# A graph network's last LayerNorm: three output groups, scaling on two engines, six stores, and another order of z scalings

## The edit

The last three tiles become one group, so that there are three groups instead of four. Tiles 5, 6 and 9 are scaled by VectorE, the others by ScalarE; VectorE takes the statistics of tile 9 ahead of the group's moments, and scales tile 5 before it finishes the last group's factors. The output is stored in six stores of one or two tiles (twelve DMAs) instead of four of one to four tiles (eight DMAs). Ahead of that, ScalarE scales the second half of z tile 1 after the square root of the last batch variance, where it did so before it took the last z tile out of PSUM; TensorE's wait counts follow.

```diff
-        OUT_GROUPS = ((0, 3), (3, 7), (7, J - 1), (J - 1, J))
+        OUT_GROUPS = ((0, 3), (3, 7), (7, J))
+        SCALED_BY_ACT = (0, 1, 2, 3, 4, 7, 8)
+        SCALED_BY_DVE = (5, 6, 9)
+        STORES = ((0, 1), (1, 3), (3, 5), (5, 7), (7, 9), (9, J))
...
-            for lo, hi in OUT_GROUPS:
-                sp.wait_ge(out_ready, min(hi, J - 1))
-                if hi == J:
-                    sp.wait_ge(last_ready, 1)
+            for lo, hi in STORES:
+                sp.wait_ge(out_ready, sum(j < hi for j in SCALED_BY_ACT))
+                at_least(sp, last_ready, sum(j < hi for j in SCALED_BY_DVE))
                 for p, e in BANDS:
                     sp.dma_start(ov[p:e, lo:hi, :], x_f[p:e, lo:hi, :]).then_inc(stored, 16)
-            sp.wait_ge(stored, 16 * len(OUT_GROUPS) * len(BANDS))
+            sp.wait_ge(stored, 16 * len(STORES) * len(BANDS))
...
             batch_std(1)
-            norm_z(1, 1)
             take_z_tile(CH - 1, 3)
             norm_z(2, 0)
             batch_std(2)
+            norm_z(1, 1)
             norm_z(2, 1)
             norm_z(3, 1)
...
-                if hi < J:
-                    act.wait_ge(out_rstd, g + 1)
-                for j in range(lo, min(hi, J - 1)):
-                    final_tile(j)
+                act.wait_ge(out_rstd, g + 1)
+                for j in SCALED_BY_ACT:
+                    if lo <= j < hi:
+                        final_tile(j)
...
             finish_scale(1)
             out_stats(7)
+            out_stats(9)
             out_moments(2)
-            out_stats(9)
-            out_moments(3)
+
+            def scale_output(j):
+                source = x_f[:, j, :] if j in ADDED_BY_DVE else ps[0:P, OUT_BANKS[j], :]
+                dve.tensor_scalar(x_f[:, j, :], source, rstd[:, j:j + 1], mv[:, j, 0:1],
+                                  ALU.mult, ALU.add).then_inc(last_ready, 1)
+
+            dve.wait_ge(out_rstd, 2)
+            scale_output(5)
             finish_scale(2)
-            finish_scale(3)
+            scale_output(6)
             dve.wait_ge(out_rstd, len(OUT_GROUPS))
-            dve.tensor_scalar(x_f[:, J - 1, :], ps[0:P, OUT_BANKS[J - 1], :], rstd[:, J - 1:J], mv[:, J - 1, 0:1],
-                              ALU.mult, ALU.add).then_inc(last_ready, 1)
+            scale_output(9)
...
-                    pe.wait_ge(z_normed_act, 2 * t - 1 + (j >= HALF))
+                    pe.wait_ge(z_normed_act, t + 2 * (j >= HALF))
```

## The program it belongs to

```python
agg = segment_sum(x[src], dst, num_segments=1250)
h = agg + x                                   # x: 1250 x 512
h = relu(h @ W1 + b1) @ W2 + b2
mean, var = jnp.mean(h, axis=0), jnp.var(h, axis=0)
h = (h - mean) * rsqrt(var + 1e-5) * gamma + beta
x = _layernorm(x + (h + x), axis=-1)          # over the 512 features of a row
```

## Where the time went without the edit

| | |
|---|---|
| median of 3 runs | 624.03 us (623.33 to 624.09) |
| the profiled execution's own time | 624.67 us |
| its span in the trace | 622.9 us |
| mean granted TensorE clock | 0.951 |
| busy: TensorE, VectorE, ScalarE | 89%, 75%, 68% of the span |
| output written | 2.56 MB, ten tiles of 125 x 2 KB |

### Its profile

One profiled execution on the slowest core, in us unless ns is written; L12 is line 12 of the kernel. 1 busy time (PEld: TensorE's weight loads), 2 busy tenths in 40 slices (PEclk: granted clock), 3 DMA queues, 4 the chain that ended last, 5 costly groups with the idle time before them and its releaser, 6 DMA issues.

```text
span 622.9 us, 7963 instructions
## 1 busy us (share of the span) xinstructions
PE 551.6 (89%) x2819; PEld 463.8 (74%) x2819; DVE 466.5 (75%) x995; ACT 425.1 (68%) x655; POOL 7.1 (1%) x27
## 2 busy tenths in 40 slices
PE   5678675699999689999999999999999989999991
PEld 2446442589999568888778867777888889999991
DVE  6899889787877578898999799999789372203274
ACT  2388999667665987678776879997983274334354
POOL 1000000000000000000000000000000020000000
PEclk9777998699999879999999999999999999999996
DMA  8100000610000700000000220000002100000005
GB/s 236 8 2 1 1 1 2 239 66 2 1 0 1 279 26 0 1 0 1 2 0 2 81 88 1 1 0 2 2 0 68 46 22 1 2 1 2 0 1 164
DMA packets 12372, 21.04 MB, mean 34 GB/s; under 512 B 2492, under 2 KB 5734, under 8 KB 12331
## 3 DMA queue, kind: packets, MB, share of 16 engines
q1 hardware_dynamic: 12331, 20.51, 10.4%
HBM read 17.95 MB, written 2.56 MB: 33 GB/s over the span
## 4 chain that ended last, share of the span: by engine, by line
PE 66%; DVE 24%; ACT 6%; issue 2%; DMA 1%; ACTq 0%; SPq 0%; DVEq 0%
PE ps L1691 11%; PE ps L1693 11%; PE ps L1692 11%; DVE oh_key L1073 5%; PE ps L1726 4%; PE ps L1727 4%; PE ps L1651 3%; PE ps L1653 3%; PE ps L1652 3%; PE ps L1666 3%; PE ps L1739 3%; PE ps L1741 3%; PE ps L1740 3%; DVE oh_src L1066 3%; DVE covered L459 2%
## 5 line engine op out<-in xcount | busy, mean ns | idle before, releaser
L1691 PE MATMUL ps<-wh,bh 128*125 128x512 f32 x360 | 148.0, 411 | 10.0 <-DVE wl L1271 6.3
L1693 PE MATMUL ps<-wh,bl 128*125 128x512 f32 x360 | 143.5, 399 | 0.0
L1692 PE MATMUL ps<-wl,bh 128*125 128x512 f32 x360 | 143.2, 398 | 0.0
L1691 PEld LDWEIGHTS ps<-wh,bh 128*125 128x125 f32 x360 | 67.8, 188 | 27.0 <-DVE wl L1271 8.2
L1693 PEld LDWEIGHTS ps<-wh,bl 128*125 128x125 f32 x360 | 67.7, 188 | 17.3
L1692 PEld LDWEIGHTS ps<-wl,bh 128*125 128x125 f32 x360 | 67.8, 188 | 14.6
L1541 PE MATMUL ps<-oh_key,oh_src 125*128 125x230 f16 (+24 forms) x315 | 54.6, 289 | 23.5 <-ACT oh_src L693 14.7
L838 ACT ACTIVATE wh<-ps 128x512 fp32r<-128x512 f32 x46 | 27.5, 597 | 51.0 <-PE ps L1693 49.6
L1541 PEld LDWEIGHTS ps<-oh_key,oh_src 125*128 125x128 f16 x315 | 27.6, 109 | 42.2 <-DVE oh_key L1073 34.4
L1281 DVE TENSOR_TENSOR bl<-duo,bh 128x1250 fp32r<-128x1250 f32 x36 | 52.2, 1450 | 0.9 <-ACT bh L846 0.9
L1271 DVE TENSOR_TENSOR wl<-ps,wh 128x512 fp32r<-128x512 f32 x46 | 31.4, 683 | 26.4 <-ACT wh L838 26.2
(11 more groups left out here) (187 smaller groups left out, 1132.9 us busy)
## 6 DMA issues: line engine op xcount, KB each, us to landing
raw<-in_L_gnn_spline_w SPq DMA_DIRECT2D x5, 2048.0 KB, 8.5
x_f<-in_x SPq DMA_DIRECT2D x1, 2240.0 KB
base<-in_L_gnn_base_w SPq DMA_DIRECT2D x6, 256.0 KB, 9.2
w_st<-in_L_gnn_W SPq DMA_DIRECT2D x1, 1024.0 KB, 6.1
w1f<-in_L_gnn_W SPq DMA_DIRECT2D x1, 1024.0 KB, 5.2
w2f<-in_L_gnn_W SPq DMA_DIRECT2D x1, 1024.0 KB, 5.3
out<-x_f SPq DMA_DIRECT2D x1, 896.0 KB
out<-x_f SPq DMA_DIRECT2D x1, 672.0 KB
```

Of the source, the lines that this page charges most:

```text
L1691: pe.matmul(o, high, wh[q % 2][:, :], start=start, stop=False)
L1692: pe.matmul(o, high, wl[q % 2][:, :], start=False, stop=False)
L1693: last = pe.matmul(o, low, wh[q % 2][:, :], start=False, stop=stop)
```

## A guess before measuring

Bound by the VectorE chain with turns to ScalarE until outputs are scaled, then by draining stores. Stream 1.85 us earlier (0.5 us from z order), less 0.15 us, gives 1.7 us: 624.03 - 1.7 = 622.3 us, range 621.2 to 623.4.

## On the chip

New time over old: 0.9959, so close to no change.

The changed kernel took 621.26 us, the median of 7 runs (619.43 to 621.94), against 624.03 us before (7 runs, 623.3 to 624.47). The ratio is 0.9959 with a 95% interval of 0.9947 to 0.9972: between 1.7 and 3.3 us faster, 2.77 us by the medians.

The account below looks back on a forecast made before the run.

Parts of the forecast that it names:

- The limit: End of the kernel: draining tiles 3 to 9, 1.79 MB near 280 GB/s, sets the end by when that stream starts.
- The z order: Last z tile: its statistics no longer wait 0.55 us for ScalarE's copy, so all that follows comes 0.5 us earlier.
- The start of the stream: Output stores: the stream starts with tile 4 at 612.35 us instead of tile 6 at 614.21 us, 1.85 us earlier.
- The sharing of the scaling: Output scaling: VectorE takes 5, 6, 9, ScalarE 7, 8; done by about 615.0 us, 2.7 us earlier, so no gap.
- the term of 0.15 us: Output stores: twelve issues instead of eight cost some of the gain; 0.15 us taken off for the smaller stores.
- The rival of the issues: Output stores: eight issues at 0.93 us each end at 619.8 us as before; 624.2 us. Chance within 0.2%: 0.29.

## Afterwards

### Why the prediction was right, and which of its steps was not

The forecast was 622.3 us (621.2 to 623.4), that is 1.7 us faster. Measured were 621.26 us, 2.77 us faster than 624.03 us, with an interval of 1.7 to 3.3 us. The direction and the mechanism held. The size did not hold so well: the time lies 0.06 us inside the lower edge of the range, 1.07 us further down than forecast. 0.64 us of that is one wrong term (below), and 0.43 us is what the medians differ by beyond the part of the changed code; that the number still fell into the range is partly luck.

The main cause: the last 1.79 MB of the output leave in one unbroken stream of DMA traffic, which ends the kernel, and the change starts this stream 1.91 us earlier and lets it end 0.49 us sooner after its start. Counted from the start of the last matmul of the layer that makes z to the end of the span (the tail), it was 24.65 us before and 22.31 us after.

- **The limit.** The forecast said that draining the stores, and not the scaling of the last tile, sets the end. With the six stores alone put into the old kernel, the last tile was scaled as late as ever (19.5 us after that matmul), and the kernel took 622.15 us, its tail 1.63 us shorter than the old one's. With all of the change but stored in three large stores, the last tile was scaled 3.2 us earlier than in the old kernel, and the kernel took 623.90 us, like the old one, 624.01 us in those runs. With tiles 5 and 6 of the changed kernel not stored, the tail was 1.16 us shorter, and not the 1.86 us of two tiles, because the stream now ran dry for a moment ahead of tile 7: draining is the limit as long as each tile is scaled before its turn, and the tiles were not far ahead of it.
- **The z order.** The forecast took the wait of 0.55 us ahead of the last BatchNorm statistics as gained whole, 0.5 us, as TensorE and VectorE were both ready by then. With the old order put back into the changed kernel the wait of 0.55 us was back, the stream started 0.54 us later, and the kernel took 622.01 us; the tail was 0.69 us longer. 0.54 us of this is the step as forecast; the rest is a draining longer by 0.21 us, less 0.06 us between the last byte and the end, and no run ties it to the z order.
- **The start of the stream.** Forecast 1.85 us earlier (tile 4 instead of tile 6, and the z order), measured 1.91 us.
- **The sharing of the scaling.** The forecast described it as what keeps the stream from running dry. It wasn't needed: with the six stores alone, ScalarE scaling all but the last tile and the last two groups still apart, there was no gap either. Two kernels that differ in the sharing and the grouping of the last three tiles alone, both with six stores and the old z order, had tails of 23.00 and 23.02 us and medians of 622.01 and 622.15 us, though the last tile was scaled 2.7 us earlier in one of them. The stream takes nearly 1 us for each tile, and tiles arrived at that pace already.
- **The step that failed** is the term of 0.15 us that was taken off for the smaller stores, a guess for which the forecast had no row. The draining of tiles 3 to 9 did not get longer by that; it got shorter, from 6.99 to 6.50 us. With the six stores alone put into the old kernel it took 6.71 us, so 0.28 us of the 0.49 us goes with the stores. This part lies at the very end: the last 100 packets took 1.38 us in the old kernel, 1.02, 1.06 and 1.10 us in three kernels with the six stores, and 1.78 us with three stores. With only the last two stores of the changed kernel merged, they took 1.38 us and the draining 6.77 us. The other 0.21 us is the difference between kernels with the same six stores (6.71 us twice, 6.50 us in the changed one) and isn't settled. Why larger stores end more slowly is not shown either. Each store is two DMAs, 112 partitions and 13. The Trainium skill's page "DMA: Bandwidth & Descriptors", section "Why a DMA increments its semaphore by 16 and not by 1", says that such a DMA is split over the largest number of engines, at most 16, that divides its outer dimension. By that rule the 13-partition DMA uses 13 engines, and in a store of three tiles each of them has three packets to send while three engines have none. The trace agrees with the split: beside the 2 KB packets it has 29 packets under 512 B for each store in every kernel (116 with four stores, 174 with six, 87 with three, 145 with five), which is 16 + 13. But the split does not explain the slow end: with the last stores merged one packet was sent at a time in the last half microsecond, at a busy share of the 16 engines below two tenths, where 13 of them would be eight tenths. Which engine sends a packet no run here shows.
- **The rival of the issues** (twelve instead of eight, at 0.93 us each) did not come about. The eight issues for tiles 3 to 9 went from 611.27 to 616.81 us, 0.69 us each, and the last bytes came 1.8 us later. Nor does their length set the end: in the two kernels with tails of 23.00 and 23.02 us, three of the last four issues took 0.67 to 1.22 us in one, and none took over 0.45 us in the other, where each pair waited for its tiles to be scaled. In the changed kernel three of the last four took 0.64, 0.72 and 1.13 us. They are long where earlier stores are still draining, so this looks like an effect of the draining and not a cost.
- **What is left.** The changed code explains 2.34 us. The medians differ by 0.43 us more, which the interval covers. The two spans differ by 3.40 us, because the matmul that the tails are counted from began at 598.22 us in one and at 597.16 us in the other; in the seven traces of this study it began between 596.18 and 598.22 us, with the same work ahead of it. The granted clock of TensorE was 0.87, 0.93 and 0.95 in the first three stretches of 100 us before, and 0.88, 0.93 and 0.97 after; behind 300 us it was 1.00 in both, until that layer was done (1.00 is the level of 2.4 GHz, a mean below it has parts at 1.2 GHz). The mean clock of an execution goes with its time in the 30 runs of the old kernel that were taken beside the experiments: the ten at 0.955 or above had a median of 623.49 us, the twelve at 0.950 or below one of 624.76 us. The profiled executions had 0.951 before and 0.957 after. But in the changed kernel's seven runs no such order is seen, and the earliest start, 596.18 us, had the lowest clock in its first 100 us, 0.85. That the clock makes the 1.06 us was not shown.

Taken together: six stores 1.63 us, z order 0.69 us (0.54 us of it by the mechanism that was forecast), sharing of the scaling 0.02 us, which is nothing, of 2.34 us.

### What to carry to other kernels

Look at the DMA rate up to the end of the span before working on the last compute steps: where it has no gap, the end moves only with the start of that unbroken stretch, with its bytes and with how it thins out, and faster compute behind its start is worth nothing as long as each piece is ready before its turn. Split stores so that the stream starts with the first tiles that are ready, and keep the last ones small: with six stores instead of four, the last 100 packets took about 0.3 us less. To value the parts of such a change, count from an instruction just ahead of the changed code: the spans here moved by up to 2 us for reasons that lie ahead of it.

### What the runs showed of the hardware

- A store of tiles 3 and 4 was issued at 611.27 us and its first packet went at 612.11 us, 0.84 us later; for the store of four tiles before it was 614.24 and 615.08 us, the same 0.84 us. "DMA: Bandwidth & Descriptors" of the Trainium skill, section "Latency and other measured facts", has about 600 ns to the first byte for DMAs issued in this way; the traces of this case show 0.84 us.
- Stores of SBUF rows of 2 KB drained at 0.93 to 1.04 us for a tile of 256 KB, least in small stores: the seven tiles took 6.50 to 6.71 us in four stores, 6.77 and 6.99 us in three, 7.27 us in two.
- One issue lasts 0.32 us (112 partitions) or 0.43 us (13 partitions) when the queue is free, though the second moves about a ninth of the bytes, and up to 2.19 us when it is full (with three stores).
